# Edge convolution on a graph: flushes at quads 1 and 4, five early quads, and loads issued after the table's stores

**Trace summary.** The page is one execution under the profiler, slowest core; times in us unless marked ns, Lnnn a source line. Parts: engine busy times, 40 slices in busy tenths (PEclk is TensorE's granted clock), DMA queues, the critical chain, the costliest instruction groups (busy, mean ns, idle before and its releaser), DMA issues.

```text
span 525.1 us, 13511 instructions
## 1 busy us (share of the span) xinstructions
PE 499.0 (95%) x3865; PEld 442.7 (84%) x3865; DVE 381.5 (73%) x1204; ACT 249.7 (48%) x693; POOL 384.7 (73%) x409
## 2 busy tenths in 40 slices
PE   7999999999999999999998999999998899999897
PEld 6888888989888889898887888898788788988785
DVE  8968868777688687767677676777577666876675
ACT  8856264445362644453624523635435424526331
POOL 7667777777777777777777777777777777777770
PEclk9999999999999999999999969999999969999999
DMA  9842232232222322322332222332223132223130
GB/s 245 227 127 57 77 83 54 73 85 77 63 71 80 80 55 75 84 76 54 81 80 77 57 76 55 80 80 80 55 75 85 50 80 70 65 75 85 50 80 25
DMA packets 30462, 42.03 MB, mean 80 GB/s; under 512 B 7773, under 2 KB 20061, under 8 KB 30453
## 3 DMA queue, kind: packets, MB, share of 16 engines
q0 software_dynamic: 12896, 26.44, 19.6%
q1 hardware_dynamic: 17557, 15.48, 10.2%
HBM read 38.42 MB, written 3.47 MB: 80 GB/s over the span
## 4 chain that ended last, share of the span: by engine, by line
POOL 38%; PE 28%; issue 16%; DVE 9%; DVEq 3%; DMA 2%; POOLq 1%; ACT 1%; ACTq 0%
POOL y_src L376 38%; PE agg_ps L948 6%; PE agg_ps L944 6%; PE edge_ps L882 5%; PE win_ps L925 4%; PE edge_ps L877 3%; DMA y_src<-y_table,idx_now 2%; DVEq L678 2%; DVE sel L626 1%; PE flush_ps L860 1%; DVE stats L514 1%; DVE agg L290 1%; DVE xn L543 1%; ACT hot L431 1%; PE flush_ps L915 1%
## 5 line engine op out<-in xcount | busy, mean ns | idle before, releaser
L376 POOL DMA_INDIRECT y_src<-y_table,idx_now x387 | 366.2, 946 | 121.9 <-issue 115.5
L460 ACT ACTIVATE h_sb<-edge_ps 128x512 f32<-128x512 f32 x106 | 63.0, 595 | 164.4 <-PE edge_ps L877 160.0
L626 DVE SCALAR_TENSOR_TENSOR sel<-agg_ps,dst_rel,ea_sb 128x168 f32<-128x168 f32 x416 | 136.6, 386 | 2.3
L882 PE MATMUL edge_ps<-c_sb,h_sb 128*128 128x128 f32 x840 | 114.8, 280 | 0.9 <-ACT h_sb L460 0.9
L882 PEld LDWEIGHTS edge_ps<-c_sb,h_sb 128*128 128x128 f32 x840 | 103.9, 195 | 11.5 <-issue 11.5
L944 PE MATMUL agg_ps<-sel,prod 128*128 128x42 f32 x728 | 93.8, 280 | 17.0 <-DVE prod L743 16.3
L944 PEld LDWEIGHTS agg_ps<-sel,prod 128*128 128x128 f32 x728 | 90.1, 195 | 22.1 <-issue 21.7
L740 DVE TENSOR_TENSOR prod<-edge_ps,y_src 128x256 f32<-128x256 f32 x91 | 38.4, 422 | 94.5 <-DMA y_src<-y_table,idx_now 50.0
L925 PEld LDWEIGHTS win_ps<-xn,hot 128*128 128x128 f32 x650 | 80.3, 195 | 30.2 <-issue 30.2
L948 PE MATMUL agg_ps<-sel,prod 128*128 128x126 f32 x728 | 105.2, 288 | 0.0
L431 ACT ACTIVATE hot<-src_sb,c_sb 128x128 f32<-128x128 int32 x330 | 104.1, 390 | 0.0
(11 more groups left out here) (108 smaller groups left out, 344.7 us busy)
## 6 DMA issues: line engine op xcount, KB each, us to landing
len_sb<-lengths_dram SPq DMA_DIRECT2D x28, 256.0 KB
y_src<-y_table,idx_now POOLq DMA_INDIRECT x387
out_dram<-out_sb SPq DMA_DIRECT2D x13, 128.0 KB
y_table<-xn SPq DMA_DIRECT2D x6, 256.0 KB, 4.1
src_sb<-src_rows_dram SPq DMA_DIRECT2D x14, 64.0 KB
out_sb<-x_dram SPq DMA_DIRECT2D x1, 832.0 KB, 7.9
ea_sb<-edge_at_dram SPq DMA_DIRECT2D x1, 832.0 KB, 5.1
out_sb<-x_dram SPq DMA_DIRECT2D x1, 512.0 KB, 5.0
```

Of the source, the lines that this page charges most:

```text
L376: pool.indirect_dma_start(y_src[:, slot, t, 0:FEAT], None, y_table[:, :], bass.IndirectOffsetOnAxis(idx_now[:, slot, t:t + 1], 0),).then_i ...
L460: nc.scalar.activation(h_sb[:, j % 2, :], edge_ps[j % GROUP][:, :], ACT.Silu, scale=C_FC1).then_inc(silu_done, 1)
L626: last = nc.vector.scalar_tensor_tensor(sel[:, i, t, :, :], places.unsqueeze(1).to_broadcast([P, NK, WIN]), dst_rel[:, bass.ds(col + t, 1) ...
L882: last = nc.tensor.matmul(edge_ps[j % GROUP][:, t * P:(t + 1) * P], h_sb[:, j % 2, t * P:(t + 1) * P], fc2_sb[:, :], start=True, stop=True)
```

**Starting point.**

| what | value |
|---|---|
| median of 3 runs | 527.83 us (527.48 to 528.48) |
| profiled execution | 526.89 us, its span 525.1 us |
| TensorE busy | 499.0 us (95%) |
| GpSimd busy | 384.7 us (73%) |
| VectorE busy | 381.5 us (73%) |
| ScalarE busy | 249.7 us (48%) |
| chain that ended last | POOL 38%, PE 28%, issue 16%, DVE 9% |

**Computes.**

```python
h = relu(layernorm(x))                    # x: 3125 nodes x 128 (32 scalars, 32 vectors of 3)
y0, y1 = attr * (h0 @ W_l10), attr * (h1 @ W_l11)        # per node
s0, s1 = attr * (h0 @ W_sc0), attr * (h1 @ W_sc1)        # self term, per node
w = silu(edge_attr_10 @ W_fc1) @ W_fc2                   # 53125 edges x 128
x0s, x1s = y0[src], y1[src]                              # a row of y for each edge
mid = [w1*x0s*ea0, w4*dot(x1s, ea1), (w2*x0s)*ea1, w3*x1s*ea0]
agg = segment_sum(mid, dst, 3125)                        # dst is sorted
z0, z1 = attr * (agg0 @ W_l20), attr * (agg1 @ W_l21)
out = x + sin(pi/8) * s + cos(pi/8) * z
```

**Change tried.**

`EARLY` goes from 4 to 5, so the fifth quad's rows also come from x and are normalised in their slot; the credits of the slots follow from `EARLY`. The two flushes of a turn move from quads 3 and 5 to quads 1 and 4. The self term's copy, matmul and addition get steps and semaphores of their own. The loads of `fc1_w` and of the edge lengths are issued after the table's stores, and the filler matmuls go from 4 to 2 each.

```diff
-EARLY = 4
+EARLY = 5
-FLUSH_AT = (3, 5)
+FLUSH_AT = (1, 4)
-FILL = 4
+FILL = 2
+        self_ps = [win_ps, agg_ps[0]]
...
+            sp.dma_start(ea_sb[:, TILES:, :], edge_at[:, TILES:, :]).then_inc(s_ea_first, 16)
+            for g, (c, n) in enumerate(GROUPS):
+                sp.wait_ge(s_ysb, g + 1)
+                sp.dma_start(y_rows[:, c:c + n, :], y_sb[:, c:c + n, :]).then_inc(s_table, 16)
             sp.dma_start(fc1_sb[:, :], fc1_w).then_inc(s_fc, 16)
             for half in range(2):
                 load_lengths(half, 0)
-            sp.dma_start(ea_sb[:, TILES:, :], edge_at[:, TILES:, :]).then_inc(s_ea_first, 16)
-            for g, (c, n) in enumerate(GROUPS):
-                sp.wait_ge(s_ysb, g + 1)
-                sp.dma_start(y_rows[:, c:c + n, :], y_sb[:, c:c + n, :]).then_inc(s_table, 16)
             sp.wait_ge(s_table, 16 * len(GROUPS))
...
             statistics(nb + 3)
+            statistics(nb + 4)
             variances(CHUNKS, EARLY * TQ)
...
-            def stage(c, half, n, adds):
+            def stage_self(c, half, n):
                 dve.wait_ge(mapped, n)
+                dve.sem_inc(waits_met, 1)
+                nc.vector.tensor_copy(h_stage[:, half, :],
+                                      h_all[:, bass.ds(c, 1), :].rearrange("p o f -> p (o f)")).then_inc(self_staged, 1)
+            def stage_sums(c, half, n, adds):
                 dve.wait_ge(summed, adds)
                 dve.sem_inc(waits_met, 1)
-                nc.vector.tensor_copy(h_stage[:, half, :], h_all[:, bass.ds(c, 1), :].rearrange("p o f -> p (o f)"))
                 nc.vector.tensor_copy(stage_sb[:, :, half, :],
                                       agg[:, :, bass.ds(c * P, P)]).then_inc(staged, 1)
...
+            def skip(c, ps, n, turn):
+                dve.wait_ge(self_mapped, n)
+                dve.wait_ge(s_out, turn * 16 + 16)
+                nc.vector.scalar_tensor_tensor(
+                    rows_of(c), ps, self_scale[:, bass.ds(c, 1)], rows_of(c),
+                    ALU.mult, ALU.add).then_inc(skipped, 1)
...
                         for k, at in enumerate(FLUSH_AT):
                             n = turn * 2 + k + 1
                             if j == at:
-                                stage(b * 2 + k, k, n, step + 2)
+                                stage_self(b * 2 + k, k, n)
+                                stage_sums(b * 2 + k, k, n, step + 2)
                                 clear(b * 2 + k, n)
                             if j == at + 2:
-                                to_output(b * 2 + k, flush_ps, n, turn)
+                                dve.wait_ge(mapped, n + 2)
+                                skip(b * 2 + k, flush_ps[:, P:2 * P], n, turn)
+                                to_output(b * 2 + k, flush_ps, n)
...
                 for half in range(2):
-                    stage(c + half, half, n + half, rounds * QUADS + 2)
+                    stage_self(c + half, half, n + half)
                 for half in range(2):
-                    to_output(c + half, last_ps[half], n + half, rounds * TURNS)
+                    stage_sums(c + half, half, n + half, rounds * QUADS + 2)
+                for half in range(2):
+                    skip(c + half, self_ps[half][:, 0:P], n + half, rounds * TURNS)
+                for half in range(2):
+                    to_output(c + half, last_ps[half], n + half)
...
-                if g >= 4:
+                if g - 4 >= len(GROUPS):
+                    pe.wait_ge(s_early, g - 3 - len(GROUPS))
+                elif g >= 4:
                     pe.wait_ge(s_ysb, g - 3)
...
-            pe.wait_ge(s_early, EARLY - 1)
+            pe.wait_ge(s_early, 3)
             fc1(0, 0)
             fc1(0, 1)
...
+            def self_map(half, n, ps, read):
+                pe.wait_ge(self_staged, n)
+                pe.wait_ge(flushed, read)
+                nc.tensor.matmul(ps, h_stage[:, half, :], w_sb[:, W_SELF:W_SELF + P],
+                                 start=True, stop=True).then_inc(self_mapped, 1)
```

More of the change, by code:

```diff
@@ L229, in edge_conv_program @@
         skipped = sem("skipped")
+        self_staged = sem("self_staged")
+        self_mapped = sem("self_mapped")
         s_wscaled = sem("s_wscaled")
@@ L315, in _ @@
             sp.dma_start(src_sb[:, :], src_rows[:, 0:P]).then_inc(s_src, 16)
-            sp.dma_start(fc1_sb[:, :], fc1_w).then_inc(s_fc, 16)
-            for half in range(2):
-                load_lengths(half, 0)
             sp.dma_start(ea_sb[:, TILES:, :], edge_at[:, TILES:, :]).then_inc(s_ea_first, 16)
@@ L323, in _ @@
                 sp.dma_start(y_rows[:, c:c + n, :], y_sb[:, c:c + n, :]).then_inc(s_table, 16)
+            sp.dma_start(fc1_sb[:, :], fc1_w).then_inc(s_fc, 16)
+            for half in range(2):
+                load_lengths(half, 0)
             sp.wait_ge(s_table, 16 * len(GROUPS))
@@ L695, in clear, with rows_of, to_output @@
                                       blank[:, :, :].to_broadcast([P, NK, P])).then_inc(cleared, 1)
-            def to_output(c, ps, n, turn):
+            def rows_of(c):
+                return out_sb[:, bass.ds(c, 1), :].rearrange("p o f -> p (o f)")
+            def skip(c, ps, n, turn):
[4 more added lines that the diff above has]
+                    ALU.mult, ALU.add).then_inc(skipped, 1)
+            def to_output(c, ps, n):
                 dve.wait_ge(mapped, n + 2)
                 dve.wait_ge(flushed, n + 1)
[L700 to L704, removed]
                 dve.wait_ge(skipped, n)
                 nc.vector.scalar_tensor_tensor(
-                    rows, ps[:, 0:P], attr_all[:, bass.ds(c, 1)], rows,
+                    rows_of(c), ps[:, 0:P], attr_all[:, bass.ds(c, 1)], rows_of(c),
                     ALU.mult, ALU.add).then_inc(flushed, 1)
+            dve.sem_inc(s_once, 1)
             dve.sem_inc(mapped, 2)
@@ L722, in _ @@
                 dve.wait_ge(moved, r * 3 + 3)
+                dve.wait_ge(s_once, r + 1)
+                dve.sem_inc(waits_met, 1)
                 dve.sem_inc(waits_met, 1)
@@ L789, in _ @@
                             if j == at:
-                                stage(b * 2 + k, k, n, step + 2)
+                                stage_self(b * 2 + k, k, n)
+                                stage_sums(b * 2 + k, k, n, step + 2)
                                 clear(b * 2 + k, n)
                             if j == at + 2:
-                                to_output(b * 2 + k, flush_ps, n, turn)
+                                dve.wait_ge(mapped, n + 2)
+                                skip(b * 2 + k, flush_ps[:, P:2 * P], n, turn)
+                                to_output(b * 2 + k, flush_ps, n)
                 nc.vector.memset(self_scale[:, 0:2 * TURNS], 0.0).then_inc(s_once, 1)
-                dve.wait_ge(s_once, r + 1)
             add_sums(last_base, (QUADS - 1) % 2, rounds * QUADS)
+            dve.wait_ge(s_once, rounds + 1)
+            dve.sem_inc(waits_met, 1)
             with nc.vector.Fori(0, PAIRS - first) as k:
@@ L901, in _, with linear @@
             fc2(0)
-            def linear(half, n, ps, read):
+            def self_map(half, n, ps, read):
[3 more added lines that the diff above has]
+                                 start=True, stop=True).then_inc(self_mapped, 1)
+            def linear(half, n, ps):
                 pe.wait_ge(staged, n)
-                pe.wait_ge(flushed, read)
-                nc.tensor.matmul(ps[:, P:2 * P], h_stage[:, half, :],
-                                 w_sb[:, W_SELF:W_SELF + P], start=True, stop=True)
                 o = ps[:, 0:P]
@@ L972, in _ @@
                                 n = (r * TURNS + b) * 2 + k + 1
-                                linear(k, n, flush_ps, n + 1)
+                                self_map(k, n, flush_ps[:, P:2 * P], n + 1)
+                                linear(k, n, flush_ps)
             for _ in range(WARM_END):
@@ L981, in _ @@
                     n = (rounds * TURNS + k) * 2 + half + 1
-                    linear(half, n, last_ps[half], n + 1 - half)
+                    self_map(half, n, self_ps[half][:, 0:P], n + 1 - half)
+                for half in range(2):
+                    linear(half, (rounds * TURNS + k) * 2 + half + 1, last_ps[half])
 def kernel(x, src, dst, edge_attr_10, edge_attr_4, node_vec1, L0_gnn_W_sc0, L0_gnn_W_sc1,
```

**Forecast.** The prediction took GpSimd's 387 gathers, one every 1.251 us, to bound the kernel. It summed 527.8 - 1.3 (gather stream) - 0.9 (self term at the end) = 525.6 us, 8 times in 10 within 523.3 to 527.7 us.

**Outcome.** The edit hardly moved the run time (+0.37%).

The changed kernel took 529.99 us in the median of 20 runs (527.26 to 532.78), the kernel before 527.76 us in 20 runs (526.79 to 530.96): a ratio of 1.0037 with a 95% interval of 1.0021 to 1.0053. It is slower, and its times lie further apart: 13 of 20 are at 529 us or more, against 2 of 20. The profiled execution took 531.43 us, so it is one of the longer ones.

A forecast was written before the change was run, and what follows sets the result against it.

The forecast's parts named there:

- an engine with slack: TensorE in each turn: an undisturbed turn takes 35.2 us against 38.8 us for GpSimd's mean of 31 gathers.
- GpSimd's stream: Gathers of table rows: four fewer save 5.0 us, starting 1.0 us later leaves 4.0 us, a wait leaves 1.3 us.
- The prediction's own sum: Start of the fifth quad's statistics: early gathers end about 28.7 us, 3.5 us more, given as about 31.8 us.
- a free slot, after 11 gathers: Table gathers may run only 11 ahead of the first product, not 15; GpSimd issues them by 42.8, waits until 45.5 us.
- the chain from statistics to first product: Start of the kernel, fifth early quad: 12.0 us from its statistics to the first product, which comes near 43.8 us.
- a way to the other side: Fifth quad's rows land some 3 us later, GpSimd's wait exceeds all saved: 529.3 us; chance of slower 0.12.
- The flush that stands before the last quad's products: Last turn: second flush comes a quad earlier, its output writes stand before the last quad's products; about even.
- The self term's own steps at the end: Last pair: self product added while TensorE works on the sums, where VectorE idled 1.23 us; 0.9 us saved, by estimate.

**Why the prediction was wrong.**

The prediction was 525.6 us, 2.2 us faster than before. Measured were 529.99 us, 2.2 us slower than the 527.76 us before.

**The main cause: the flushes after quads 1 and 4, by way of TensorE's clock at the very end.** With nothing but the flushes put back after quads 3 and 5 the kernel took 527.11 us, ratio 0.9994 [0.9981, 1.0007] to the kernel before: 2.88 us less than the changed one. With the first flush after quad 1 and the second put back after quad 5 it took 529.38 us, 2.27 us more than with both put back, so it is the first flush that makes most of it.

In the profiles this is a halving of TensorE's clock (1.2 of 2.4 GHz granted) within the last 20 us. Four profiles of the changed kernel, unedited, show it best. In three the clock was halved for 7 to 10 us somewhere behind 505 us, and their spans are 528.7 to 530.8 us. In the fourth it stayed full until the last matmul, and the span was 525.4 us (527.26 us of time). It was halved there too with the fifth early quad alone undone (528.9 us) and with the second flush alone put back (530.4 us). The three profiles with the first flush after quad 3 have no halving there, and their spans are 524.0 to 525.1 us. With the clock halved, quad 6's first product to the last tile took 10.03 us (511.08 to 521.11), with full clock 6.59 us (510.35 to 516.94). The counts of long runs fit: at 529 us or more were 13 of 20 runs of the changed kernel and 7 of 12 with the second flush alone put back, but only 2 of 12 with both put back and 2 of 20 of the kernel before.

In earlier turns a halving mostly cost nothing. TensorE's full-clock turn is 35.2 us in the kernel before and 35.45 us in the changed one, GpSimd's is 38.8 us, so TensorE catches up: the kernel before had halvings from 305 and from 421 us, two turns of 42.0 us with them, and still ended in time. Where that slack was taken away, early halvings did cost. With four matmuls per turn added that compute nothing, TensorE's turn was 36.3 us, and the one run profiled with these and five early quads, the longest of its kernel, had four halvings between 80 and 422 us, entered its last turn at 494.0 us instead of near 482 us, and took 537.36 us with a full clock in the last turn.

The step that failed: the prediction treated TensorE as an engine with slack and put its clock at nothing. The slack was there in every turn but the last, and the last sets the end. A halved clock there adds 3.3 us or more.

Why the earlier first flush makes the clock fall is not settled. It falls more often all through the kernel: 4 to 6 times between 45 us and the end of the last flush in the four profiles of the changed kernel, twice in the kernel before, and never in the one with only the flushes put back. In the four profiles in which a fall hit quads 5 to 7, TensorE's only gap over 1 us of the last turn begins at 504.9 to 507.5 us, ahead of quad 5's sums, and the clock fell within 4 us behind it; the two profiles of the changed kernel whose clock stayed full there had no gap over 0.5 us at that place. But with the first flush after quad 3 a gap of 1.1 to 1.3 us lies at 494 to 495 us, and no fall followed it. Filling the gap with four idle matmuls moved the fall 10 us on and left the median at 529.78 us, against 528.24 us without them. And with the same fillers and five early quads TensorE had no gap over 0.25 us behind 50 us, and its clock still fell four times. So the step from gap to clock was argued, and the runs do not bear it out as the whole cause.

The Trainium skill, TensorE: Matmul & The Clock Gate, Part 1, says that the clock has two levels, half or full, set by how busy the engine has lately been, and that the moment of a change varies from run to run because the observation doesn't start with the kernel. Two levels and the variation from run to run are what the traces show (0.50 and 1.00; halved at the end in three of four profiles of one and the same kernel). The Trainium skill's section on HAM oscillation in the same page puts falls down to gaps of the engine; the falls without a gap over 0.25 us do not fit that alone.

**GpSimd's stream: the sign was wrong.** The prediction kept 1.3 us of the 4.0 us that four fewer gathers bring, with quad 8's first gather at 45.5 us. Measured, it started at 47.59 us, 0.7 us later than before (46.86 us), and the last one 1.3 us later (512.25 against 510.94 us); the other 0.6 us are small differences in the length of single gathers. The 2.1 us between 45.5 and 47.59 us have four parts. The prediction's own sum was 0.4 us short: 28.7 us and 3.5 us make 32.2 us, not 31.8 us. The early gathers ended 0.2 us later (28.90 us). The rows of the fifth quad were there 4.2 us after its last gather (28.90 to 33.07 us), not 3.5 us. And the first thing that GpSimd lacked was not a free slot, after 11 gathers, but quad 7's index after 8: ScalarE stages it inside its loop, which it enters only behind the whole chain of early rows. It came at 42.78 us, and GpSimd stood from 39.09 to 43.79 us. Before, the same copy came at 36.80 us and nobody waited for it. By an estimate from these rows this last part is 0.8 us, since quad 8's index was staged again by 46.8 us. That the chain from statistics to first product takes 12.0 us was right (33.07 to 45.05 us).

With the fifth early quad alone undone the kernel took 528.24 us, and with the flushes back as well 526.34 us against 527.11 us. In these two pairs of profiles the last gather is 0.9 and 1.2 us earlier without the fifth quad. So it costs about 1 us by the profiles, in place of bringing 1.3 us; the times point the same way, but their differences (1.75 and 0.77 us) are not clear of the spread.

The prediction named a way to the other side, 529.3 us, by a wait of GpSimd that exceeds all that was saved. The wait did exceed it, and the measured time is close to that number, but this is luck: with that wait in place and the flushes put back the kernel took 527.11 us.

**The flush that stands before the last quad's products: not even, but +0.9 us.** At full clock, quad 6's first product to quad 7's first tile took 3.69 us in the changed kernel (510.35 to 514.04) and 2.83 us before (509.83 to 512.66). With only the flushes put back it is 2.84 us (510.38 to 513.22). The two writes to the output, 0.85 us from 513.19 us on, take the difference.

**The self term's own steps at the end: right in sign, but 0.6 us and not 0.9 us.** From the last tile to the end of the span the changed kernel took 8.5 us at full clock (516.94 to 525.4), the kernel before 9.6 us (515.48 to 525.1). With the flushes put back it is 9.1 us, and 9.0 us with the fifth quad undone as well. So the self term's steps bring 0.6 us, and the rest comes from the second flush, which no longer stands there. The change without its fifth quad and its flush places had a median 1.3 us below that of the kernel before, ratio 0.9989 [0.9973, 1.0005], so a gain in time isn't shown.

At full clock the terms add up: the stream +0.5 us (511.47 against 510.94), the last turn +0.9 us, the end -1.2 us, together +0.3 us after rounding, and 525.4 against 525.1 us is what the spans say. The halved clock at the end adds 3.3 us or more to most runs, and that is the result.

**What to carry to other kernels.**

Slack of an engine is a number per stage: TensorE had about 3.5 us in every turn and none in the last, where a halved clock adds 3.3 us or more. When a kernel's times spread (here 5.5 us against 4.2 us, and 13 of 20 at 529 us or more against 2), take several profiles and compare the last stretch of a short run with that of a long one before any term of a sum is blamed. And when a prefetch is made deeper by a detour, ask for every input of the next transfer which engine delivers it and behind what: here the index, staged inside another engine's loop, ran out before the slots did.

**What the runs showed of the hardware.**

TensorE's granted clock halved for 3.4 to 10.2 us at a time in the middle of the kernels, also without a visible gap. With fillers added and five early quads it fell at 118 us for 10.2 us, after TensorE had been busy for 4.65 of the 5 us from 112.5 to 117.5 us, with no gap over 0.25 us. In the kernel before, the falls from 305 and from 421 us came with gaps: 3.77 of 5 and 3.74 of 5 us busy ahead of them. The moment differed from run to run of one kernel: in the four profiles of the changed kernel the last fall ahead of the end of the matmuls began at 509, 510, 470 and 518 us. Adding matmuls that compute nothing did not keep the clock up.

A row gather by GpSimd kept its mean of 1.25 to 1.26 us in all profiles, but the landing of the rows moved: 3.5 us from the end of the last early gather to VectorE's statistics before the change, and 4.2 us with it.
